# Attention logits from two fp32r parts in row halves, retention scores in row strips

**Profile.** How to read it: one execution, slowest core, us unless ns; L and a number is a source line. 1 busy time by engine, 2 the same in 40 slices (tenths; PEclk the granted TensorE clock), 3 DMA queues, 4 the chain that set the end, 5 groups by cost and what they waited for, 6 DMA issues and landing times.

```text
span 548.3 us, 7029 instructions
## 1 busy us (share of the span) xinstructions
PE 473.5 (86%) x2494; PEld 232.5 (42%) x2494; DVE 335.0 (61%) x705; ACT 249.1 (45%) x435; POOL 95.9 (17%) x92
## 2 busy tenths in 40 slices
PE   5478998799899988997999978997999787988787
PEld 2223242225466443234655333343644424643534
DVE  3858766387666798176565794476587616345612
ACT  1216656266653436564663346553434564212031
POOL 8417016003420021013310030001000201000200
PEclk9858999599999989998999999998999899999788
DMA  3994208109010720056010900091100000100101
GB/s 110 107 145 131 123 2 103 12 6 142 9 40 2 91 25 1 1 117 76 18 23 13 104 2 0 22 121 15 40 1 2 1 1 0 39 1 1 39 1 39
DMA packets 19658, 23.67 MB, mean 43 GB/s; under 512 B 3100, under 2 KB 17576, under 8 KB 19368
## 3 DMA queue, kind: packets, MB, share of 16 engines
q1 hardware_dynamic: 19624, 23.23, 26.7%
HBM read 6.31 MB, written 2.10 MB: 15 GB/s over the span
## 4 chain that ended last, share of the span: by engine, by line
PE 61%; DVE 15%; DMA 8%; SPq 6%; issue 5%; ACT 4%; POOL 1%; POOLq 0%; DVEq 0%; ACTq 0%
PE ps L455 34%; PE mx_ps L455 9%; PE pv_ps L455 8%; DMA kr<-split 7%; PE st_ps L455 7%; SPq L399 6%; DVE negmax L1130 6%; PE ps L491 1%; ACT probs L833 1%; DMA hn<-xt 1%; DVE qkf L995 1%; ACT z_high L782 1%; DVE bst L869 1%; PE ps L526 1%; DVE hn L883 1%
## 5 line engine op out<-in xcount | busy, mean ns | idle before, releaser
L1130 DVE TENSOR_REDUCE negmax<-mx_ps 128x1 f32<-128x512 f32 x256 | 166.2, 682 | 72.7 <-PE mx_ps L455 71.1
L833 ACT ACTIVATE probs<-st_ps 128x512 f32<-128x512 f32 x256 | 145.7, 598 | 137.8 <-PE st_ps L455 136.4
L455 PE MATMUL mx_ps<-kr,qr 96*128 96x512 bf16 x256 | 104.7, 412 | 36.0 <-DMA kr<-split 25.1
L455 PE MATMUL st_ps<-qr,kr 98*128 98x512 bf16 x256 | 100.5, 396 | 2.3 <-ACT probs L833 1.9
L455 PEld LDWEIGHTS mx_ps<-kr,qr 96*128 96x128 bf16 x256 | 25.2, 100 | 120.3 <-DVE negmax L1130 62.6
L455 PE MATMUL pv_ps<-probs,vaug 128*32 128x512 f32 x512 | 72.3, 639 | 0.0
L455 PEld LDWEIGHTS st_ps<-qr,kr 98*128 98x128 bf16 x256 | 25.1, 100 | 22.9 <-ACT probs L833 12.6
L995 DVE TENSOR_TENSOR qkf<-ps,rpack 128x512 f32<-128x512 f32 x32 | 21.7, 687 | 19.9 <-PE ps L455 19.3
L1219 POOL TENSOR_TENSOR grs<-gvar,mhalf 128x2 f32<-128x2 f32 x4 | 2.8, 690 | 151.0 <-DVE gvar L1032 151.0
L1190 POOL TENSOR_TENSOR vaug<-vstage,fpack 128x512 f32<-128x512 f32 x8 | 10.6, 1331 | 97.0 <-PE pv_ps L455 97.0
L455 PE MATMUL ps<-qblk,hid 128*128 128x512 f32 x48 | 25.6, 625 | 0.0
(11 more groups left out here) (212 smaller groups left out, 729.9 us busy)
## 6 DMA issues: line engine op xcount, KB each, us to landing
qr<-split SPq DMA_DIRECT2D x48, 128.0 KB, 4.8
kr<-split SPq DMA_DIRECT2D x48, 128.0 KB, 7.5
hn<-xt SPq DMA_DIRECT2D x4, 512.0 KB, 4.6
hid<-weights SPq DMA_DIRECT2D x1, 1920.0 KB, 10.7
qblk<-hid SPq DMA_DIRECT2D x12, 128.0 KB, 2.5
out_dram<-hn SPq DMA_DIRECT2D x6, 256.0 KB
rpack<-rest SPq DMA_DIRECT2D x1, 1223.0 KB, 5.5
hid<-front_weights SPq DMA_DIRECT2D x1, 512.0 KB, 3.9
```

Of the source, the lines that this page charges most:

```text
L455: return nc.tensor.matmul(o, a, b, start=start, stop=stop, skip_group_check=check)
L833: nc.scalar.activation(probs[:, kt % 2, j, :], st_ps[:, step % 2, :], ACT.Exp).then_inc(exp_done, 1)
L1130: nc.vector.tensor_reduce(negmax[:, n % 2, m % GS:m % GS + 1], mx_ps[:, m % 2, :], AX, ALU.max, negate=True).then_inc(max_done, 1)
```

**Old kernel.**

| what | value |
|---|---|
| time, median of 3 runs | 547.3 us (545.74 to 548.69) |
| profiled execution, its span | 548.3 us |
| TensorE products busy | 473.5 us (86%) |
| TensorE weight loads busy | 232.5 us (42%) |
| VectorE busy | 335.0 us (61%) |
| ScalarE busy | 249.1 us (45%) |
| GpSimd busy | 95.9 us (17%) |
| mean granted TensorE clock | 0.937 of full |
| share of TensorE in the chain that ended last | 61% |
| share of DMA in that chain | 8% |

**Reference program.**

```python
# softmax attention, 16 heads of 16
logits = jnp.einsum('bhqd,bhkd->bhqk', q, k) / math.sqrt(HEAD_DIM)
attn = jax.nn.softmax(logits, axis=-1)
vals = jnp.einsum('bhqk,bhkd->bhqd', attn, v)
...
# retention, 8 heads of 32: a scan over 513 tokens
S = g * S + k_t[..., :, None] * v_t[..., None, :]
y_t = jnp.einsum('bhde,bhd->bhe', S, q_t)
```

**Patch.** q and k are each split into a high and a low fp32r part, and three products of parts (high by high, high by low, low by high) stand in 48 rows, 50 with the rows of the maximum. Even heads lie in rows 0 to 63 of the array, odd heads in rows 64 to 127, so `qr` and `kr` hold 8 pairs instead of 16 heads. The factor 0.25 moves into the Exp. The order of the maxima within a group of 16 steps is by query tile, then head. ScalarE writes the high part, VectorE the low part straight from PSUM; the second and third splittings and GpSimd's share in them go. The retention scores are computed for each head from its own strip of 32 rows of the feature tile, four chunks into one bank, so that `qblk` and its DMAs go; a mask is applied by head, and the output stage of a feature tile comes after its four heads.

```diff
-PARTS = 6
+SLOTS, HEAD_PAIRS = 2, NH // 2
+SLOT_ROWS = P // SLOTS
+PARTS = 3
-Q_PART = [0, 0, 1, 1, 0, 2]
-K_PART = [0, 1, 0, 1, 2, 0]
+Q_PART = [0, 0, 1]
+K_PART = [0, 1, 0]
+LOGIT_SCALE = 0.25
+AMASKS = 1
...
-    "A00": 27, "A01": 27, "Y00": 28, "A02": 28, "Y01": 28, "A03": 28, "Y02": 29, "A10": 31, "Y03": 31, "A11": 31,
-    "Y10": 31, "A12": 31, "Y11": 31, "A13": 31, "Y12": 33, "Y13": 33, "GM": 35, "GV": 37, "WO0": 40, "WO1": 40,
+    "A00": 27, "A01": 27, "A02": 27, "A03": 28, "Y0": 29, "A10": 30, "A11": 30, "A12": 30, "A13": 31, "Y1": 33, "GM": 35, "GV": 37, "WO0": 40, "WO1": 40,
...
-        split = sb("split", [P, 2, 3, KC, S], BF16)
-        qr = sb("qr", [KM, NH, S], BF16)
-        kr = sb("kr", [KM, NH, S], BF16)
+        split = sb("split", [P, 2, 2, KC, S], F32R)
+        qr = sb("qr", [P, HEAD_PAIRS, S], F32R)
+        kr = sb("kr", [P, HEAD_PAIRS, S], F32R)
...
                         for g in range(PARTS):
-                            sp.dma_start(dst[HD * g:HD * (g + 1), HH * half:HH * (half + 1), :],
-                                         split[:, i, part[g], half, :]).then_inc(rep[half], 16)
+                            for slot in range(SLOTS):
+                                at = SLOT_ROWS * slot
+                                sp.dma_start(dst[at + HD * g:at + HD * (g + 1), pairs, :].bitcast(F32),
+                                             split[at:at + SLOT_ROWS, i, part[g], half, :].bitcast(F32)).then_inc(rep[half], 16)
...
-                    if name == "RQ1":
...
-                        for j in range(RQ):
-                            sp.dma_start(qblk[RD * j:RD * (j + 1), :, j, :],
-                                         tails[b].rqT[RD * j:RD * (j + 1), :, :]).then_inc(qblk_in, 16)
...
-                    inc_full(mm(o[:, :], tails[b].rkT[:, ft, c * P:(c + 1) * P], qblk[:, ft, :, c * P:(c + 1) * P], True, True), key)
+                    rows = slice(RD * j, RD * (j + 1))
+                    for c in range(QT):
+                        at = slice(c * P, (c + 1) * P)
+                        last = mm(o[:, at], tails[b].rkT[rows, ft, at], tails[b].rqT[rows, ft, at], True, True)
+                    inc_full(last, key)
...
-                    head, q = m % STEPS // QT, m % QT
+                    q, j = m % GS // HG, m % HG
+                    pair, slot = divmod(HG * (m // GS % NG) + j, SLOTS)
+                    at = SLOT_ROWS * slot
...
-                    mm(mx_ps[:, m % 2, :], qr[0:KR, head, q * P:(q + 1) * P], kr[0:KR, head, :], True, True)\
+                    mm(mx_ps[:, m % 2, :], qr[at:at + KR, pair, q * P:(q + 1) * P], kr[at:at + KR, pair, :], True, True)\
...
-                    mm(st_ps[:, step % 2, :], kr[:, head, kt * P:(kt + 1) * P], qr[:, head, :], True, True)\
+                    mm(st_ps[:, step % 2, :], kr[at:at + KM, pair, kt * P:(kt + 1) * P], qr[at:at + KM, pair, :], True, True)\
...
-                        nc.scalar.activation(split[:, i, 0, half, :], bank(key)[:, :], ACT.Identity,
-                                             bias=hbias[:, i, half:half + 1], scale=0.5).then_inc(first_part, 1)
-                    inc_drained(nc.scalar.activation(qkf[:, i, :], bank(key)[:, :], ACT.Identity,
-                                                     bias=hbias[:, i, half:half + 1], scale=0.5), key)
...
+                    nc.scalar.activation(split[:, i, 0, half, :], bank(key)[:, :], ACT.Identity,
+                                         bias=hbias[:, i, half:half + 1]).then_inc(first_part, 1)
...
-                    nc.scalar.activation(probs[:, kt % 2, j, :], st_ps[:, step % 2, :], ACT.Exp).then_inc(exp_done, 1)
+                    nc.scalar.activation(probs[:, kt % 2, j, :], st_ps[:, step % 2, :], ACT.Exp,
+                                         scale=LOGIT_SCALE).then_inc(exp_done, 1)
...
+                    dve.wait_ge(first_part, 4 * b + 2 * half + i + 1)
+                    inc_drained(nc.vector.scalar_tensor_tensor(
+                        out=split[:, i, 1, half, :], in0=bank(key)[:, :], scalar=hbias[:, i, half:half + 1],
+                        in1=split[:, i, 0, half, :].bitcast(F32), op0=ALU.add, op1=ALU.subtract), key)
```

More of the change, by code:

```diff
@@ L148, in product_of @@
 def product_of(name, b):
-    return (name[:2] if name[0] == "Y" else "U2" if name[0] == "Q" else name, b)
+    return ("U2" if name[0] == "Q" else name, b)
 def banks():
@@ L172, with by_slot @@
 Tail = namedtuple("Tail", "h hn hT hid qT rqT rkT rv ktok state")
+def by_slot(ap):
+    return ap.rearrange("p (h e s) -> p h s e", e=SLOT_ROWS, s=SLOTS)
 def repeat(ap, axis, n):
@@ L229, in vit_tower @@
         negmax = sb("negmax", [P, 2, GS])
-        mparts = sb("mparts", [P, 2, GS], BF16)
-        mrows = sb("mrows", [2 * GS, P], BF16)
+        mparts = sb("mparts", [P, SLOTS, 2, GS // SLOTS], BF16)
+        mrows = sb("mrows", [2 * GS, P], F32R)
         oT = sb("oT", [P, S])
@@ L242, in vit_tower @@
         hbias = sb("hbias", [P, 2, KC])
-        qblk = sb("qblk", [P, KC, RQ, S])
+        amask = sb("amask", [P, AMASKS, RQ, S])
         first_state = sb("first_state", [P, KC, P])
@@ L302, in vit_tower @@
         cP = sb("cP", [P, B], F32R)
-        chid = qkf[:, 0, 0:FT * B].rearrange("p (f b) -> p f b", b=B)
-        cQ = qkf[:, 1, 0:B]
+        chid = amask[:, 0, 0, 0:FT * B].rearrange("p (f b) -> p f b", b=B)
+        cQ = amask[:, 0, 1, 0:B]
         st_ps = ctx.enter_context(nc.psum_tensor("st_ps", [P, 2, S], F32))
@@ L318, in vit_tower @@
         m_split, m_rows = sem("m_split"), sem("m_rows")
-        qk_parts = sem("qk_parts")
-        first_part, qk_rest, second_part = sem("first_part"), sem("qk_rest"), sem("second_part")
+        first_part = sem("first_part")
+        bias_in = sem("bias_in")
         rep = [sem("rep0"), sem("rep1")]
@@ L385, in _ @@
             sp.dma_start(staged[0][:, first:], front_weights[:, first:]).then_inc(wv_in, 16)
+            for slot in range(SLOTS):
+                sp.dma_start(hbias[SLOT_ROWS * slot:SLOT_ROWS * (slot + 1), :, :].rearrange("p i c -> p (i c)"),
+                             front[:, foff["qbias"].start:foff["kbias"].stop]
+                             .rearrange("(d r s) c -> s d r c", d=HD, s=SLOTS)[slot]).then_inc(bias_in, 16)
             for it, t, step, todo in walk:
@@ L395, in _ @@
                         sp.wait_ge(st_full, STEPS * b - (STEPS // 2 if half == 0 else 0))
+                    if not b and not half:
+                        sp.wait_ge(ones_done, SLOTS)
+                    pairs = slice(HH // 2 * half, HH // 2 * (half + 1))
                     for i, (dst, part) in enumerate(((qr, Q_PART), (kr, K_PART))):
-                        sp.wait_ge(qk_parts, 4 * b + 2 * half + i + 1)
+                        wait_drained(sp, (f"F{'QK'[i]}{half}", b))
                         for g in range(PARTS):
-                            sp.dma_start(dst[HD * g:HD * (g + 1), HH * half:HH * (half + 1), :],
-                                         split[:, i, part[g], half, :]).then_inc(rep[half], 16)
+                            for slot in range(SLOTS):
+                                at = SLOT_ROWS * slot
+                                sp.dma_start(dst[at + HD * g:at + HD * (g + 1), pairs, :].bitcast(F32),
+                                             split[at:at + SLOT_ROWS, i, part[g], half, :].bitcast(F32)).then_inc(rep[half], 16)
                 if step == REST_LOAD:
@@ L418, in _ @@
                         g = b % NG
-                        for i in range(2):
-                            sp.dma_start(qr[KR + i:KR + i + 1, HG * g:HG * (g + 1), :],
-                                         mrows[GS * i:GS * (i + 1), :]).then_inc(m_rows, 16)
-                    if name == "RQ1":
[L423 to L427, removed]
-                        for j in range(RQ):
-                            sp.dma_start(qblk[RD * j:RD * (j + 1), :, j, :],
-                                         tails[b].rqT[RD * j:RD * (j + 1), :, :]).then_inc(qblk_in, 16)
+                        for slot in range(SLOTS):
+                            at = SLOT_ROWS * slot + KR
+                            sp.dma_start(qr[at:at + 2, HG // SLOTS * g:HG // SLOTS * (g + 1), :].bitcast(F32),
+                                         mrows[GS * slot:GS * (slot + 1), :].bitcast(F32)).then_inc(m_rows, 16)
                     if name in ("V0", "V1"):
@@ L514, in stage @@
                     return
-                if name[0] not in "YQ" or name[-1] == "0":
+                if name[0] != "Q" or name == "Q0":
                     wait_free(pe, key)
@@ L534, in stage @@
                         weights = whole("wq" if name[1] == "Q" else "wk").rearrange("p (a b) -> p a b", a=KC)
-                        features_out(key, weights, xT, int(name[2]))
+                        at = P * int(name[2])
+                        for k in range(KC):
+                            for slot in range(SLOTS):
```

(131 more changed lines are left out.)

32 lines of the change are left out of this document (8 added, 24 removed), and 7 rows, old and new, of tables (AT, AT_LAST).

**Estimate beforehand.** TensorE was taken to set the pace through most of the loop (473.5 of 548.3 us busy), elsewhere VectorE's maxima reduction at 682 ns a step. 547 - 31 - 9 - 7 + 3 = 503 us, 8 times in 10 between 472 and 533.

**Outcome.** The edit cost 5.4% of the run time.

The changed kernel takes 578.21 us (median of 4 runs, 571.29 to 579.77), the kernel before 547.66 us beside it: ratio 1.0536, 95% interval 1.0481 to 1.059. It is slower by 30.5 us. Executions that took over 1.5% longer than the fastest of the same kernel are listed, but the comparisons leave them out.

A forecast was written before the change was run, and what follows sets the result against it.

The forecast's parts named there:

- row halves run side by side, for 31 us: Logits products of the loop: the two of a step, in opposite row halves, overlap; 51 us saved, 31 reaching the end.
- the 0.2 of the forecast: Logits products of the loop: time in us saved per overlapping pair, of about 0.43 us each, over 256 pairs.
- two fp32r parts cost what six bf16 products did: Logits products: an fp32r pass costs about the same, 0.23 us between issues against 0.21, so precision alone brings nothing.
- the retention strips bring 9 us: Retention scores, 48 records of 625 ns: two or three of four row strips could run together, saving 9 us.
- the start brings 7 us: Chain before the first product: two bf16 splittings less, with the copies' waits 25.1 us in all; 7 us saved.
- 4 less: Start and splittings: 7 us saved before the first product, about 3 us added by sixteen VectorE subtractions behind ScalarE copies.
- The way to a slower end: Logits loop: fp32r at fp32's price, or no overlap with VectorE waits, near 573 us; chance of slower 0.08.
- fp32's price in a half-height tile: Logits products: fp32r in a half-height tile runs as slowly as fp32, about 0.44 us a record more; slower overall 0.08.
- new waits of VectorE: Loop: halves do not overlap while VectorE's waits stall the maxima; 0.1 us more a step, near 573 us; slower 0.08.
- The 0.44 us a record: Logits products in half-height tiles: the extra time per record if fp32r ran at fp32's price, cited from the profile rows.

**Why the prediction was wrong.**

The forecast was 503 us; 578.2 were measured.

**The main cause.** Products that contract 48 or 50 of the 128 rows left TensorE at 1.2 GHz in long stretches, and that took more than running side by side gave. With both logits products of a step moved into the same half of the rows, one after the other, the kernel took 618.6 us at a granted clock of 0.84 of full speed; with the same products in the same order over 112 and 114 rows it took 565.2 us at 0.92. Only the height differs between the two (and the numbers that flow through it, since the one gives odd heads the logits of even ones and the other adds those of a pair), and it is worth 53.4 us. In the first, TensorE was busy for all of the 20 us from 58 to 78 us at half clock, its products 0.43 us apart without a pause; a run of full-height products brought the full clock and 0.23 us. The Trainium skill ("TensorE: Matmul & The Clock Gate", What's actually happening) says that the gate goes by how busy the engine has been: the trace shows an engine that the profile calls busy throughout and that stays at half clock, so here busy time alone doesn't tell the clock. Height alone doesn't either: from 240 to 260 us the changed kernel runs its half-height pairs at full clock. What else decides stays open.

**That row halves run side by side, for 31 us.** They do run side by side: the two products of a step start together. Against the same height one after the other it gave back some 40 us (618.6 to 578.2). But the height had cost 53.4 us, so in place of full height the halves cost 13.0 us (565.2 to 578.2). The saving was counted at a clock that was taken as given; that is the step that failed. It was also put too high at full clock: pairs follow 0.35 us apart, where two fp32r products one after another take 0.46 us at full height, so a pair saves 0.1 us and not the 0.2 of the forecast. Where no other stage falls, four steps take 3.31 us in the kernel before, 3.54 with fp32r parts at full height, and 3.31 in the changed kernel, where the product for the maxima waits for VectorE's reduction: the overlap gives back what fp32r had added, and no more.

**That two fp32r parts cost what six bf16 products did.** Off by some 12 us: at full height and with the retention scores as before, the kernel took 560.5 us, against 548.1 beside it, at a clock no lower than that of the kernel before. The price of 0.23 us between issues was read in an unbroken run of products; after other work 0.34 us pass, which the same stretch of the kernel before shows too (220.83 to 221.17 us), and a weight load takes 202 ns instead of 100. The Trainium skill ("TensorE: Matmul & The Clock Gate", Weight-path perf modes) keeps its fast weight load from FP32 inputs; the fp32r loads here agree with that, at 202 ns. The Trainium skill ("TensorE: Matmul & The Clock Gate", LDWEIGHTS) says that the columns, not the rows, set the time of a load; the trace agrees, with 219 ns for 48 rows in the kernel with both products in one half (more of it at half clock) and 202 ns for 112 rows.

**That the retention strips bring 9 us.** Alone they brought nothing: 547.1 us, ratio 0.9925 to 1.0009. They hardly ran side by side: in that kernel 192 records of strips keep TensorE busy for 21.7 us, where the 48 records against `qblk` took 25.6 (three quarters of the products in either). Beside the half-height logits they cost some 15 us (ratio to the kernel before 1.027 without them, 1.0536 with them), and the clock fell from 0.888-0.914 to 0.854-0.868; beside full-height logits they cost 4.7 us (560.5 to 565.2). That their quarter height lowers the clock as the half height does fits these, but was not isolated.

**That the start brings 7 us.** TensorE's wait for the copies of k did fall, from 25.1 to 14.0 us, but the first Exp starts at 54.3 us instead of 52.4. With the logits at full height and the strips it starts at 51.2, so the height has part in it. Nothing reached the end.

**What each step was off by.** Taken in this order, the fp32r parts with their start and their splittings brought some 12 us more where the forecast had 4 less, the strips beside them 4.7 us more where it had 9 less, and the halves 13.0 us more where it had 31 less. Of the 75 us between the forecast and the time the halves make 44, the parts some 17 and the strips some 14. In another order the shares move: without the strips the halves cost nothing that can be told from noise (ratio 1.027, 1.0185 to 1.0354, with halves; 1.0222, 1.0154 to 1.029, at full height), since the lower clock and the overlap weigh the same there. So the 13 us belong to the halves and the strips together.

**The way to a slower end** was named as fp32's price in a half-height tile, or new waits of VectorE. Its 573 us come near the measured time by another road, which is luck: a half-height product at full clock lasts 0.39 to 0.50 us in the records, as one of full height does, and VectorE's reduction kept its 683 ns. The 0.44 us a record that it gave as fp32's extra price doesn't come out of the rows it named, which differ by 0.21 us (625 against 412 ns).

**Is it the clock, or does the clock only go along?** Executions of one program differ by the clock. With the logits changed and the retention scores as before, one took 559.2 us at 0.914 and one 566.4 us at 0.888: 7 us for 30 us more at half speed (2 x 0.112 x 566 less 2 x 0.086 x 559). Of the changed kernel, one took 571.3 us at 0.868 and one 579.8 us at 0.855: 8.5 us for 17 us more. At these two rates the 99 us which the change adds at half speed would be worth 23 or 49 us, an estimate from two pairs, against the 30.5 measured. So the clock can carry most of the loss or more than all of it; the 12 us of the fp32r parts come at an unchanged clock, and the overlap gives some back. How the 30.5 us split between the three is not shown more closely.

**What to carry to other kernels.**

Read the granted clock of every stretch before and after a change that packs small products into parts of the array: a product over few rows may be as busy in the profile and still leave the engine at 1.2 GHz, and then every other product pays too. Ask first whether TensorE sets the pace in the stretch that is to gain; where another engine does, overlap only frees time. Read a price where the products stand as they will in the new kernel, not in an unbroken run. Two changes need not add up: the strips cost nothing beside the bf16 logits and some 15 us beside the half-height ones.

**What the runs showed of the hardware.**

- The height of a product bears on the clock: 0.50 against 1.00 in the same 20 us with 48/50 and 112/114 rows. It doesn't settle it: half-height pairs ran at 1.00 from 240 to 260 us of the changed kernel.
- Half-height products in opposite halves start together, but pairs stand 0.35 us apart at full clock, not the 0.23 us of a single product in an unbroken run.
- An fp32r product that follows another kind of work keeps the next one 0.34 us away at full clock, against 0.23 us in a run; a bf16 one 0.23 against 0.22.
- A full-height product and a half-height pair stand 0.72 us apart at half clock, in either order, against 0.59 us from one pair to the next. The Trainium skill ("TensorEngine Tiling (Array Packing)", Key Properties) says that a change of the tiling mode drains the engine; from a pair to a full-height product the 0.13 us more agree with it.
